# A shorter assumed duration for the exponentials of the expert layers in the planner of a transformer kernel

## What was changed

The planner's duration of one exponential becomes a table by layer. It stays 0.997 for layer a and is 0.97 in place of 0.997 for f1 and f2. No instruction is added or taken away; only the order of the jobs on the engines can differ, and with it PSUM banks and slots.

```diff
 C_S = 0.216
+C_E = {"a": 0.997, "f1": 0.97, "f2": 0.97}
 C_WARM = 0.32
...
-            job(("E", i), "ACT", 0.997, -2000 + i * 1e-3,
+            job(("E", i), "ACT", C_E[L], -2000 + i * 1e-3,
                 [("S", i), ("neg", L, p, set_of(L, c // 2))] + ([("PV", i - NRING)] if i >= NRING else []))
```

## What the kernel has to compute

```python
x = x + attn_a(layernorm(x))   # "a": causal softmax attention, 16 heads of 64
x = x + ffn(layernorm(x))      # "f1": expert layer
x = x + attn_b(layernorm(x))   # "b": gated retention: q, v, g projections, a scan over time, layer norm, o projection
x = x + ffn(layernorm(x))      # "f2": the same expert layer again

def ffn(h):                    # attention without a mask, whose projections are mixtures of experts
    top_vals, top_idx = top_k(relu(h.mean(axis=1) @ gw1.T + gb1) @ gw2.T + gb2, 2)
    gates = softmax(top_vals)
    q = svd_moe(h, qWm, qU, qS, qV, qb, top_idx, gates) * 64 ** -0.5
    k = svd_moe(h, kWm, ...); v = svd_moe(h, vWm, ...)
    ctx = softmax(q @ k.T) @ v          # 16 heads of 64, 2048 x 2048 each
    return svd_moe(ctx, oWm, ...)
# svd_moe: x @ Wm.T + sum over 2 of 8 experts, gate * ((x @ V.T) * S) @ U.T, rank 16, + b
```

## Where the time went without the edit

| | |
|---|---|
| time, median of 2 runs | 1940.41 us (1940.05 to 1940.77) |
| the profiled execution's own time | 1938.45 us |
| span of its slowest core (core 1) | 1936.9 us |
| spans of the 8 cores | 1927.8 to 1936.9 us |
| TensorE matmul busy | 1832.2 us (95%) |
| ScalarE busy | 1466.2 us (76%) |
| VectorE busy | 873.4 us (45%) |
| GpSimd busy | 645.9 us (33%) |

### Its profile

How to read it: one execution, slowest core, us unless ns; L and a number is a source line. 1 busy time by engine, 2 the same in 40 slices (tenths; PEclk the granted TensorE clock), 3 DMA queues, 4 the chain that set the end, 5 groups by cost and what they waited for, 6 DMA issues and landing times.

```text
span 1936.9 us, 55461 instructions; the slowest of 8 cores (1927.8 to 1936.9 us)
## 1 busy us (share of the span) xinstructions
PE 1832.2 (95%) x21055; PEld 1010.5 (52%) x21055; DVE 873.4 (45%) x1612; ACT 1466.2 (76%) x1482; POOL 645.9 (33%) x850
## 2 busy tenths in 40 slices
PE   7999999999999999999899999999999998999998
PEld 3444554454455555555556444444455555555554
DVE  5566444675443223333344768875533223332221
ACT  3646777786079999999999243343099999999997
POOL 4767656212152203323432212133243012334221
PEclk9999999998999999999999999999999999999999
DMA  6465443653121003251333804436101011111242
GB/s 134 66 122 114 57 72 52 149 163 107 37 60 43 21 10 75 64 108 41 103 111 110 155 1 136 126 103 182 54 19 43 21 32 43 43 42 64 97 140 95
DMA packets 101873, 155.75 MB, mean 80 GB/s; under 512 B 55792, under 2 KB 62960, under 8 KB 101360
## 3 DMA queue, kind: packets, MB, share of 16 engines
q1 hardware_dynamic: 79056, 119.60, 20.2%
q0 software_dynamic: 20544, 31.46, 11.5%
q10 hardware_dynamic: 2016, 1.15, 0.3%
HBM read 138.55 MB, written 33.55 MB: 89 GB/s over the span
## 4 chain that ended last, share of the span: by engine, by line
PE 74%; ACT 12%; issue 7%; POOL 3%; DVE 3%; ACTq 1%; DVEq 0%; DMA 0%; POOLq 0%; SPq 0%
PE psd L1227 15%; PE psx L1255 13%; ACT MISC L1310 12%; PE psx L1168 9%; PE psd L1191 7%; PE psd L1187 5%; PE psd L1168 5%; PE psx L1187 5%; PE psd L1161 4%; PE psx L1161 4%; PE psx L1191 1%; PE psd L1195 1%; PE psx L1171 1%; PE psd L1145 1%; POOL MISC L1736 1%
## 5 line engine op out<-in xcount | busy, mean ns | idle before, releaser
L1310 ACT ACTIVATE MISC<-psd,NEGC 128x1024 bf16<-128x1024 f32 x1312 | 1344.0, 1124 | 224.1 <-PE psd L1227 184.6
L1255 PEld LDWEIGHTS psx<-VT,MISC 128*128 128x128 bf16 x10368 | 393.0, 97 | 183.8 <-issue 133.4
L1255 PE MATMUL psx<-VT,MISC 128*128 128x65 bf16 x10368 | 468.8, 194 | 10.2 <-DVE MISC L1522 4.1
L1227 PE MATMUL psd<-XA,KT 64*128 64x256 bf16 x4096 | 315.3, 272 | 37.6 <-ACT MISC L1310 34.2
L1227 PEld LDWEIGHTS psd<-XA,KT 64*128 64x128 bf16 x4096 | 165.8, 94 | 175.6 <-issue 157.2
L1168 PE MATMUL psx<-XB,MISC 128*128 128x512 bf16 x848 | 227.5, 379 | 7.9 <-DVE KMX L1451 4.9
L1699 POOL TENSOR_TENSOR MISC<-KT 128x512 bf16<-128x512 bf16 x96 | 100.3, 1044 | 246.6 <-DVE KT L1432 199.4
L1699 POOL TENSOR_TENSOR MISC<-XA 128x512 bf16<-128x512 bf16 x64 | 66.8, 1044 | 264.5 <-DVE XA L1445 199.0
L1742 POOL TENSOR_TENSOR XB<-XB 128x1024 f32<-128x1024 f32 x32 | 75.1, 2351 | 136.3 <-DMA XB<-Xs 136.3
L1187 PE MATMUL psx<-W,XA 128*128 128x512 bf16 x440 | 116.6, 382 | 1.7 <-issue 0.9
L1168 PEld LDWEIGHTS psx<-XB,MISC 128*128 128x128 bf16 x848 | 72.1, 97 | 82.8 <-issue 30.8
(11 more groups left out here) (196 smaller groups left out, 2122.0 us busy)
## 6 DMA issues: line engine op xcount, KB each, us to landing
Xs<-XA SPq DMA_DIRECT2D x32, 512.0 KB, 4.7
XB<-Xs SPq DMA_DIRECT2D x32, 512.0 KB, 3.4
XA<-xin SPq DMA_DIRECT2D x16, 512.0 KB, 5.2
MISC<-fWk SPq DMA_DIRECT2D x16, 512.0 KB, 3.9
MISC<-fWq SPq DMA_DIRECT2D x16, 512.0 KB, 3.5
MISC<-fWo SPq DMA_DIRECT2D x16, 512.0 KB, 3.4
Xs<-XB SPq DMA_DIRECT2D x16, 512.0 KB, 2.8
XA<-Xs SPq DMA_DIRECT2D x16, 512.0 KB, 5.0
```

Of the source, the lines that this page charges most:

```text
L1227: ins = mm(pd[:, h * 512 + kb * 256 + q0:h * 512 + kb * 256 + 256], ks[64 * h:64 * h + 64, :], q[64 * h:64 * h + 64, q0:], start=True, sto ...
L1255: ins = mm(o[:, g0:g0 + 65], w, vhead(2 * c["m"] + kb, 2 * p + h), start=c["first"] and kb == 0 and qb == 0 and h == 0, stop=c["last"] and ...
L1310: s_.activation(RING[i % NRING], PSD[P.slot[i]][:], AF.Exp, bias=NEGC[:, nc_:nc_ + 1], scale=ASCALE if L == "a" else 1.0).then_inc(aX, 1)
```

## Forecast, written ahead of the run

The prediction took ScalarE to bound the two expert attentions. From 1940.4 us it took off 3 us of gain and added 4 us for slipped filler work, about 1941 us, with a range of 1929 to 1954.

## Timing with the edit

Run time went up by 1.2%.

The kernel became slower: 1963.55 us after, 1940.41 us before, ratio 1.0117 with a 95% interval of 1.0101 to 1.0133. That is 23 us, outside the predicted range of 1929 to 1954. Executions in which one die ran disturbed are left out of every ratio and comparison here, so a time given for an experiment is its ratio times 1940.41 us. The profiled execution took 1963.55 us.

What follows compares the result with a forecast made beforehand.

Steps and rivals of the forecast that it cites:

- ScalarE bounds the two expert layers: Both expert attentions: ScalarE was said to be the limit, busy 98.6 to 99.4 us in slices of 100 us.
- The four slices that the prediction read: Four 100 us stretches of the expert attentions, said to hold 98 to 99 exponentials each, ScalarE busy 98.6 to 99.4 us.
- An exponential takes 1.003 us back to back, and 0.97 is 0.033 short: ScalarE in the expert attentions: one exponential said to take about 1.003 us, so 0.997 is a little short, 0.97 0.033 us.
- The gain is 2 to 4 us: Both expert layers together: scores placed earlier would cut ScalarE's small waits, mostly for scores, and gain 2 to 4 us.
- 14 us of filler slip in each layer, and most of it fits in TensorE's waits or is paid behind the last exponential, 3 to 6 us: TensorE, expert layers: 14 us of work slips in each; existing waits take most, 3 to 6 us of the 14 are lost.
- A loss counted as a share of the shortening, 0.027 us for each exponential: Expert layers: 0.027 us less filler for each of 512 exponentials was counted as 14 us of slipped TensorE work per layer.
- The sentence on a loss of 39 us: Whole kernel: slower by over 2%, chance 0.03, would need all slipped work of both layers paid and as much again.

## Review

### Why the prediction was wrong

**The main cause.** In each expert layer ScalarE now stands still once, for 16.0 and 16.2 us on core 1, waiting for the softmax bound of head pair 7. The bound needs the row norms of all of that pair's K, and the last K projection came 10.9 us later on TensorE than before, while ScalarE wanted the bound 4.9 us sooner. With the exponentials of pair 7 given the bound of pair 6, which takes these two waits away, and the shortened duration kept everywhere, the kernel took 1937.3 us in place of 1963.1 (1.0117 x 1940.41). That is the whole measured loss of 23 us and 3 us more.

**"ScalarE bounds the two expert layers": right.** It is busy 99.84 of the 100 us from 700 to 800 in the changed kernel, so a wait of ScalarE there has to be paid for. The two waits, 32.2 us on core 1, made the two layers 21.6 us longer; everything else in them closed up by 10.6 us. The four slices that the prediction read have 98.6 to 99.3 us, not 99.4.

**"An exponential takes 1.003 us back to back, and 0.97 is 0.033 short": a little off.** The 1.003 was an average, busy time by count. The median from start to start on core 1 is 0.997 us before and 0.996 after, so the planner's old constant was right for an exponential that nothing holds up, and 0.97 is 0.027 short. The Trainium skill, page "ScalarE: Activation LUTs", section "What ACT_TABLE_LOAD costs", gives 280 ns + 0.833 ns per element with a pointer bias and an overlap of some 93 ns back to back, from which a pitch of 1.04 us would be an estimate. The trace has 1.116 us for one exponential before and 0.997 us of pitch, and the measurement decides.

**"The gain is 2 to 4 us": right in size, not in kind.** With the long waits taken away the kernel is 3 us faster than before (0.4 to 6 us by the interval). The prediction expected it from ScalarE's waits for scores. In that run, though, those waits are as long as before (11.5 us in both expert layers on core 1, 11.1 before); what became less is the time outside waits, 1035.7 us before and 1030.8 then, as the exponentials follow each other a little closer. Assumed at 0.993, just before the wait appears, it is 4 us faster (1936.1 us).

**"14 us of filler slip in each layer, and most of it fits in TensorE's waits or is paid behind the last exponential, 3 to 6 us": this is the step that failed.** It priced the slipped filler as a sum of work that has to be finished by the end of the layer. Its due date is not the end of the layer. Filler contains the projections of the next head pair, behind which hang the squares, the norms and the bound, and ScalarE, which takes its exponentials in order, cannot pass a missing bound. Before, that bound had 2.2 us to spare on the chip (2.6 in the plan, up to the start of the exponential). The prediction had no term for this: the 2.2 us were in the trace, and the planned waits of 13.6 and 12.3 us could have been read from the planner's own result. What the runs showed in its place are two waits for the bound, 16.0 and 16.2 us. Behind the last exponential nothing was paid: 13.2 us from the start of the last exponential to the end before, 12.4 after, and 330.4 and 331.5 us from the last exponential of f1 to the first of f2.

**A loss counted as a share of the shortening, 0.027 us for each exponential: wrong in form.** With 0.993 assumed, the kernel took 1936.1 us. With 0.99 it took 1957.5, and ScalarE's waits for the bound were 13.9 and 6.6 us. With 0.97 only from the first tile of pair 7 on it took 1939.8 us. The time jumps where the bound starts to be late. The sentence on a loss of 39 us is off as well: the slipped work of both layers, all paid, is 28 us, and 11 us more are wanted, not as much again; the loss that came needed none of it.

**Why the projection came so much later.** With less filler in each tile, the projections of pair 6 and then of pair 7 start later: VectorE wrote the first K chunk of pair 7 at 891.77 us before and at 903.39 after, 11.6 us later, and it is the first of eight projection groups of which the needed one is the last. Two of those ahead of it are Q projections that are wanted only 32 tiles later, from the 409th on. With these two put behind the K projections and nothing else changed, the waits were 8.8 and 6.4 us, and the kernel took 1944.70 and 1947.33 us in two runs. During the wait itself three matmuls of other filler went ahead of the ones matmul of the norms, in the same PSUM bank. The first two ran while GpSimd still squared and summed. The sum was there at 936.91 us, and the ones matmul started at 939.00, behind the third; before, it started 0.15 us after the sum (925.98 and 926.13). These are the 2.2 us by which the steps became longer.

**Why 32 us of waits cost only 23.** On core 1, the 10.6 us by which the rest of the two layers became shorter are 6.1 us of other waits of ScalarE (11.1 before, 5.0 after) and 4.5 us of closer exponentials (1035.7 us outside waits before, 1031.2 after). With the two long waits taken away the second part stays, 1030.6 to 1031.6 us on all eight cores, and the first is gone: the other waits are 8.8 to 15.5 us, against 11.1 to 13.1 before. New among them are waits ahead of the 383rd tile, 2.8 and 2.1 us, whose scores need the last K projection of pair 7. In the changed kernel that projection is done within the long wait.

**What isn't settled.** Why the exponentials follow each other a little closer with 0.97 was not tested; fewer scores that come a little late, too little to show as a wait, would fit. No kernel with 0.97, without any long wait and with pair 7's own bound was run. With pair 7's late Q projections moved there are only two times, so the loss that is left there, 4.5 to 7.1 us, has no interval.

### What to carry to other kernels

In a kernel with a static order, ask of the filler what it feeds and how long before its use the product is ready: the smallest such margin (2.2 us here), not the sum of slack (15 to 21 us of TensorE's waits ahead of scores in each layer), says how far the order may be pushed. A planner's constant can have an edge, as here: the same edit was 4 us faster at 0.993 and 17 us slower at 0.99, so read the plan's own idle times for the bounding engine before a run, and look for one long wait rather than for many short ones when the time jumps. Put the producer of such a value ahead of filler of the same PSUM bank that is wanted later.

### What the runs showed of the hardware that was not expected

During the long wait of ScalarE TensorE ran short of work, and its granted clock fell. Busy time of core 1 after, in stretches of 5 us around the first wait:

```profile
925.00:930.00 5.00, 4.25 (x53) 2.19 (x50) 2.00 (x4) 1.67 (x2) 2.19 (x2) 1.00 0.07 16
930.00:935.00 5.00, 2.64 (x10) 0.90 (x10) 1.55 (x3) 0.00 (x0) 1.46 (x2) 1.00 0.09 20
935.00:940.00 5.00, 1.55 (x3) 0.30 (x3) 2.39 (x4) 0.00 (x0) 2.03 (x3) 0.64 0.95 356
940.00:945.00 5.00, 1.65 (x11) 0.70 (x12) 1.07 (x2) 2.32 (x3) 4.55 (x7) 0.50 0.38 150
945.00:950.00 5.00, 5.00 (x65) 3.65 (x66) 0.00 (x0) 5.00 (x6) 5.00 (x3) 0.50 0.00 0
950.00:955.00 5.00, 3.93 (x66) 2.62 (x66) 1.20 (x3) 5.00 (x6) 3.77 (x5) 1.00 0.07 16
```

TensorE was busy 2.64 and then 1.55 of 5 us, its granted clock fell from 1.00 (2.4 GHz) to 0.64 on average and to 0.50 (1.2 GHz) for the next 10 us, and it was back at 1.00 behind a stretch of 5 us of full work. The second long wait shows the same: 0.50 from 1800 to 1810 us. A score step of eight matmuls took 0.61 us ahead of the wait and 1.03 us behind it, and the ones matmul inside it 0.59 in place of 0.38 us. It cost ScalarE little: from 945 to 950 us it was busy the whole stretch. In the 1.00 stretch the eight matmuls of the last K projection took 1.89 us, which is (1.89 - 0.38) / 7 = 0.216 us apart. The Trainium skill, page "TensorE: Matmul & The Clock Gate", section "Back-to-back issue gap", gives N / 2.4 + 2.5 ns for an isolated matmul, 215.8 ns for 512 columns, and the trace agrees with that figure. For a stream of matmuls with their weight loads, which this is, the same section gives about 131 ns; the trace shows 216, and the measurement decides.
